# Self-attention scores as plain fp32 products by feature rows, with the mask from one table

## The diff under test

Queries and keys are now stored in plain fp32, one part each, with the features in their own order, and the row stage no longer makes the rest parts. Pairs of batches are loaded with the 512 features on 4 x 128 partitions, into four buffers. The scores of a head are a plain fp32 product over its 32 feature rows; the four heads of one such step lie in four row groups of the array and write four banks. The mask is added by one fp32r product over two rows per quarter, 400 columns wide, from a table for all batches that is loaded once into two rows of each row group. The copies of thirds are gone. The mixing goes round the quarters of the output partitions, where it went through one quarter after another. The order of the work on TensorE, VectorE and ScalarE in a batch changes, and the loops over batches are written out. The core of the diff:

```diff
-        self.q_stack = m.sb("q_stack0", [SCORE_ROWS, H, 2 * QR], F32R)
-        self.k_stack = m.sb("k_stack0", [SCORE_ROWS, H, 2 * S], F32R)
-        second = m.sb("q_stack1", [P, H * 2 * QR], F32R), m.sb("k_stack1", [P, H * 2 * S], F32R)
-        self.q_second, self.k_second = [t[0:SCORE_ROWS, :].rearrange("p (h n) -> p h n", h=H) for t in second]
-        self.parts = [f32(t[:, 0:3 * KT * 2 * P]).rearrange("p (a k n) -> p a k n", a=3, k=KT) for t in second]
-        self.unit_column, self.gate = m.sb("unit_column", [STACK, 1]), m.sb("gate", [P, 1])
+        self.q_pair = [m.sb(f"q_pair{i}", [P, KT, 2 * QR]) for i in range(PAIR_BUFS)]
+        self.k_pair = [m.sb(f"k_pair{i}", [P, KT, 2 * S]) for i in range(PAIR_BUFS)]
+        table_space = m.sb("table_space", [P, B * TW], F32R)
+        self.table_rows = table_space[:].rearrange("p (b n) -> p b n", b=B)
+        size = 3 * KT * 2 * P
+        self.parts = [f32(table_space[:, i * size:(i + 1) * size]).rearrange("p (a k n) -> p a k n", a=3, k=KT)
+                      for i in range(2)]
+        self.unit_column, self.gate = m.sb("unit_column", [P, 1]), m.sb("gate", [P, 1])
...
-def load_stacks(engine, qk_parts, q_stack, k_stack, first, landed, whole=True):
-    for stack, at, places in ((q_stack, SIDE, ((0, 0, 2), (2, 0, 1))), (k_stack, 0, ((1, 2, 2), (0, 2, 1)))):
-        for place, part, parts in places if whole else places[:1]:
-            src = qk_parts[part:part + parts].rearrange("a (d h) n -> (a d) h n", h=H)
-            engine.dma_start(f32(stack[place * HD:(place + parts) * HD, :, at:at + 2 * S]),
-                             src[:, :, bass.ds(first * S, 2 * S)]).then_inc(landed, 16)
-def load_tables(engine, table_dram, q_stack, k_stack, first, landed):
-    for odd in range(2):
-        of_batch = table_dram[bass.ds(first + odd, 1)].rearrange("a r n -> r a n")
-        at = QUERIES_AT + odd * SIDE
-        engine.dma_start(f32(k_stack[STACK:SCORE_ROWS, :, odd * S:(odd + 1) * S]),
-                         repeated(of_batch[:, :, 0:S], 1, H)).then_inc(landed, 16)
-        engine.dma_start(f32(q_stack[STACK:SCORE_ROWS, :, odd * QR:(odd + 1) * QR]),
-                         repeated(of_batch[:, :, at:at + QR], 1, H)).then_inc(landed, 16)
-def copy_registers(pool, q_stack, unit_column, copies_done):
-    unit = repeated(repeated(unit_column[:].unsqueeze(2), 1, H), 2, REG)
+def load_pair_of_batches(engine, qk_turned, begin, u):
+    buf = u % PAIR_BUFS
+    for n, (pair, at) in enumerate(((begin.q_pair[buf], SIDE), (begin.k_pair[buf], 0))):
+        src = qk_turned[n].rearrange("(k p) n -> p k n", p=P)
+        engine.dma_start(pair[:, :, at:at + 2 * S], src[:, :, u * 2 * S:(u + 1) * 2 * S]).then_inc(begin.pair_in[buf], 16)
+def load_tables(engine, table_dram, begin):
+    for j in range(HPT):
+        engine.dma_start(f32(begin.table_rows[j * HD:j * HD + 2, :, :]), table_dram.rearrange("b a n -> a b n")
+                         ).then_inc(begin.table_in, 16)
+def copy_registers(pool, begin, u):
+    q_pair = begin.q_pair[u % PAIR_BUFS]
+    unit = repeated(repeated(begin.unit_column[:].unsqueeze(2), 1, KT), 2, REG)
+    pool.wait_ge(begin.pair_in[u % PAIR_BUFS], 16 * PAIR_LOADS * (u // PAIR_BUFS + 1))
     for to, at in ((0, SIDE), (2 * QR - SIDE, SIDE + S)):
-        rows = q_stack[0:STACK, :, at:at + REG]
-        pool.tensor_tensor(q_stack[0:STACK, :, to:to + REG], rows, unit, ALU.mult).then_inc(copies_done, 1)
+        pool.tensor_tensor(q_pair[:, :, to:to + REG], q_pair[:, :, at:at + REG], unit, ALU.mult
+                           ).then_inc(begin.copies_done, 1)
...
-                sp.wait_ge(qk_hi_done, 2 * t + 2)
-                sp.wait_ge(qk_lo_done, 2 * t + 2)
+                sp.wait_ge(qk_copied, 2 * t + 2)
                 for n in range(2):
-                    for part, tile in enumerate((qk_hi[u % 2][n], qk_lo[u % 2][n])):
-                        dst = qk_parts[2 * n + part].rearrange("(k p) n -> p k n", p=P)
-                        sp.dma_start(dst[:, :, u * 2 * P:u * 2 * P + width], f32(tile[:, :, 0:width])
-                                     ).then_inc(qk_stored[u % 2], 16)
+                    dst = qk_parts[n].rearrange("(k p) n -> p k n", p=P)
+                    sp.dma_start(dst[:, :, u * 2 * P:u * 2 * P + width], qk_t[u % 2][n][:, :, 0:width]
+                                 ).then_inc(qk_stored[u % 2], 16)
...
-                act.activation(by_depth(qk_rows[:, 0, :]), by_head(product[0][:]), ACT.Copy).then_inc(q_out, 1)
+                act.activation(qk_rows[:, 0, :], product[0][:], ACT.Copy).then_inc(q_out, 1)
...
+                    act.activation(qk_t[u % 2][n][:, :, half(t)], turned_qk[n][:], ACT.Copy, scale=scale).then_inc(qk_copied, 1)
...
-                for n, scale in enumerate((-LOGIT_SCALE, 1.0)):
-                    dve.wait_ge(qk_hi_done, 2 * t + n + 1)
-                    dve.scalar_tensor_tensor(qk_lo[u % 2][n][:, :, half(t)], turned_qk[n][:], scale,
-                                             qk_hi[u % 2][n][:, :, half(t)], ALU.mult, ALU.subtract).then_inc(qk_lo_done, 1)
...
-            def exponentials(b, odd, j):
+                mixed = out_bank[b % 2][:, 0:KT * QR].rearrange("p (k q) -> p k q", k=KT)
+                act.activation(ot_hi[:], mixed[:, :, rows:rows + S], ACT.Copy).then_inc(ot_hi_done, 1)
+            def exponentials(b, j):
                 act.wait_ge(shift_done, b * HPT + j + 1)
+                if b:
+                    act.wait_ge(p_turned, (b - 1) * HPT + j + 1)
                 for k in range(KT):
                     at = j * KT + k
                     last = act.activation(prob[:, j, k, :], scores[0:QR, j, k * S:(k + 1) * S], ACT.Exp,
-                                          bias=shift[:, at:at + 1], scale=-1.0, accum_out=total[odd][:, at:at + 1])
+                                          bias=shift[:, at:at + 1], scale=-1.0, accum_out=total[b % 2][:, at:at + 1])
                 last.then_inc(exp_done, 1)
-            def copy_third(buf, before, n):
-                act.wait_ge(pair_in[buf], pair_landed(buf, before))
-                heads = slice(n * HPT, (n + 1) * HPT)
-                act.activation(q_stack[buf][2 * HD:3 * HD, heads, SIDE:SIDE + 2 * S],
-                               f32(q_stack[buf][0:HD, heads, SIDE:SIDE + 2 * S]), ACT.Copy).then_inc(q_third, 1)
-            def body(b, i, deep, pair, before, last, u, more=True):
-                odd = i % 2
-                if before:
-                    high_part(b - 1, 1 - odd)
-                buf, turns, pieces = thirds_in(i, before, more)
-                half = len(pieces) // 2
-                if not last:
-                    exponentials(b + 1, 1 - odd, 0)
-                    exponentials(b + 1, 1 - odd, 1)
-                for n in pieces[:half]:
-                    copy_third(buf, u + turns, n)
-                if not last:
-                    exponentials(b + 1, 1 - odd, 2)
-                    exponentials(b + 1, 1 - odd, 3)
-                for n in pieces[half:]:
-                    copy_third(buf, u + turns, n)
-                if not before:
-                    act.wait_ge(shared.raw_in[3], 16)
-                    act.activation(w_hi[:], raw, ACT.Copy).then_inc(w_split, 1)
...
+            for b in range(B):
+                if b + 1 < B:
+                    exponentials(b + 1, 0)
+                if b:
+                    high_part(b - 1)
+                if b + 1 < B:
+                    for j in range(1, HPT):
+                        exponentials(b + 1, j)
+                if b == 0:
+                    split_weights()
...
+                more = b + 1 < B
+                if more:
+                    shift_of(b + 1, 0)
+                if b:
+                    fold_registers(b - 1)
+                turn_back(b, 0)
+                if more:
+                    shift_of(b + 1, 1)
+                if b:
+                    split_mix(b - 1)
+                turn_back(b, 1)
+                if more:
+                    invert(b + 1, 0)
+                turn_back(b, 2)
+                if more:
+                    shift_of(b + 1, 2)
+                    shift_of(b + 1, 3)
+                turn_back(b, 3)
+                if more:
+                    invert(b + 1, 1)
+                if b:
+                    result(b - 1)
+                if more:
+                    invert(b + 1, 2)
+                    invert(b + 1, 3)
...
+            def score(b, banks):
+                u, odd = divmod(b, 2)
+                q, k_rows = q_pair[u % PAIR_BUFS], k_pair[u % PAIR_BUFS]
+                queries_at = QUERIES_AT + odd * SIDE
+                if banks[0] == 0:
+                    pe.wait_ge(table_in, 16 * HPT)
+                    pe.wait_ge(pair_in[u % PAIR_BUFS], 16 * PAIR_LOADS * (u // PAIR_BUFS + 1))
+                    pe.wait_ge(copies_done, 2 * u + 2)
+                if b:
+                    pe.wait_ge(exp_done, (b - 1) * HPT + banks[-1] + 1)
```

(231 more changed lines are left out.)

199 lines of the change are left out of this document (49 added, 150 removed).

## The program it belongs to

```
qkv = (x @ W_qkv).reshape(Bx, Nx, 3, H, D)          # Bx 32, Nx 100, H 16, D 32
q, k, v = (qkv[:, :, 0], qkv[:, :, 1], qkv[:, :, 2])
...
sim = (qg_n[None, None] * q_n).sum(-1).mean(-1)      # q_n: queries from token 5 (REG) on
sim = (sim - sim.min()) / (sim.max() - sim.min())
pos = sim > 0.9
logits = jnp.einsum('bqhd,bkhd->bhqk', q * scale, k)
def masked_attn(tok_mask):
    key_mask = jnp.concatenate([jnp.ones((Bx, REG), bool), tok_mask], axis=1)
    l = jnp.where(key_mask[:, None, None, :], logits, -jnp.inf)
    a = jax.nn.softmax(l, axis=-1)
    return jnp.einsum('bhqk,bkhd->bqhd', a, v)
x_pos = masked_attn(pos)
x_neg = masked_attn(~pos)
reg_out = (x_pos[:, :REG] + x_neg[:, :REG]) * 0.5
tok_out = jnp.where(pos[:, :, None, None], x_pos[:, REG:], x_neg[:, REG:])
out = jnp.concatenate([reg_out, tok_out], axis=1).reshape(Bx, Nx, Cx)
return out @ W_proj + b_proj
```

## Where the time went without the edit

| | value |
|---|---|
| median of three runs | 2549.43 us (2546.49 to 2551.34) |
| profiled execution | 2558.12 us, its span 2556.3 us |
| TensorE busy over the span | 2458.9 us (96%) |
| VectorE busy | 1833.8 us (72%) |
| ScalarE busy | 1375.4 us (54%) |
| GpSimd busy | 509.9 us (20%) |
| first scores of the self stage | at 2262.9 us of the span |
| moved by DMA | 369.16 MB, mean 144 GB/s |

### Profiler output for the unedited kernel

The page is one execution under the profiler, slowest core; times in us unless marked ns, Lnnn a source line. Parts: engine busy times, 40 slices in busy tenths (PEclk is TensorE's granted clock), DMA queues, the critical chain, the costliest instruction groups (busy, mean ns, idle before and its releaser), DMA issues. The chain is left out here.

```text
span 2556.3 us, 47641 instructions
## 1 busy us (share of the span) xinstructions
PE 2458.9 (96%) x17128; PEld 2210.8 (86%) x17128; DVE 1833.8 (72%) x3050; ACT 1375.4 (54%) x3052; POOL 509.9 (20%) x412
## 2 busy tenths in 40 slices
PE   7999999999999999999999999999968999979998
PEld 6889999999999999999999999999966878867787
DVE  7567777777777777777777777777757656657886
ACT  3355555555555555555555555555543434458996
POOL 0311111111111111111111111111114433324553
PEclk9999999999999999999999999999958999979999
DMA  7645554555554555554555554555548999988772
GB/s 222 207 120 132 130 136 112 131 128 131 127 136 114 129 130 128 134 130 116 127 132 129 130 129 121 128 130 129 125 110 165 226 227 212 172 194 177 179 174 68
DMA packets 310584, 369.16 MB, mean 144 GB/s; under 512 B 125398, under 2 KB 217974, under 8 KB 310390
## 3 DMA queue, kind: packets, MB, share of 16 engines
q1 hardware_dynamic: 308550, 365.01, 59.4%
q10 hardware_dynamic: 1840, 1.49, 0.2%
HBM read 151.83 MB, written 72.57 MB: 88 GB/s over the span
## 5 line engine op out<-in xcount | busy, mean ns | idle before, releaser
L740 DVE TENSOR_TENSOR c_parted<-c_prob,c_parted 128x600 fp32r<-128x600 f32 x512 | 400.7, 783 | 365.6 <-ACT c_prob L686 365.6
L864 PE MATMUL c_mix<-c_parted,c_v 120*66 120x200 f32 (+1 forms) x3072 | 549.4, 272 | 0.7 <-DVE c_parted L740 0.6
L849 PEld LDWEIGHTS c_pair<-c_q_stack,c_k_stack 100*120 100x120 f32 (+1 forms) x3072 | 522.2, 187 | 8.3 <-ACT c_prob L686 3.2
L849 PE MATMUL c_pair<-c_q_stack,c_k_stack 100*120 100x100 f32 (+1 forms) x3072 | 524.6, 228 | 3.6 <-DVE c_parted L740 2.1
L682 ACT ACTIVATE c_parted<-c_pair 128x600 fp32r<-128x600 f32 x512 | 344.5, 673 | 285.5 <-PE c_pair L849 285.1
L726 DVE TENSOR_REDUCE c_peak<-c_pair 100x1 f32<-100x724 f32 x512 | 457.0, 908 | 54.9 <-PE c_pair L811 39.5
L864 PEld LDWEIGHTS c_mix<-c_parted,c_v 120*66 120x66 f32 (+1 forms) x3072 | 421.3, 141 | 3.1 <-DVE c_parted L740 0.9
L664 ACT ACTIVATE c_v<-c_work 120x512 fp32r<-120x512 f32 (+1 forms) x192 | 115.6, 602 | 442.4 <-PE c_work L91 442.4
L686 ACT ACTIVATE c_prob<-c_pair 128x600 f32<-128x600 f32 x512 | 341.7, 667 | 0.0
L617 POOL TENSOR_TENSOR c_ct_lo<-e_stage,c_ct_hi 128x722 fp32r<-128x722 f32 x64 | 111.9, 1749 | 746.6 <-ACT c_ct_hi L650 746.6
L811 PE MATMUL c_pair<-c_k_stack,c_q_stack 96*100 96x362 f32 x1024 | 254.2, 329 | 0.0
(11 more groups left out here) (212 smaller groups left out, 5336.4 us busy)
## 6 DMA issues: line engine op xcount, KB each, us to landing
c_k_stack<-c_k_hi SPq DMA_DIRECT2D x1024, 90.2 KB, 2.1
e_stage<-in_ctx SPq DMA_DIRECT2D x32, 1444.0 KB, 6.4
c_k_stack<-c_k_lo SPq DMA_DIRECT2D x512, 90.2 KB, 2.1
c_q_stack<-q_parts SPq DMA_DIRECT2D x192, 100.0 KB, 2.4
mix_parts<-w_mixed SPq DMA_DIRECT2D x64, 200.0 KB, 3.2
p_q_stack<-qk_parts SPq DMA_DIRECT2D x11, 800.0 KB
p_k_stack<-qk_parts SPq DMA_DIRECT2D x11, 800.0 KB
r_x_rows<-in_x SPq DMA_DIRECT2D x25, 256.0 KB, 11.0
```

Source lines behind the costliest of these rows:

```text
L740: dve.tensor_tensor(p[:, :, 1, :], prob[i % 2][:], p[:, :, 0, :], ALU.subtract).then_inc(p_lo_done, 1)
L849: return pe.matmul(pair[i % 2][0:r, t // (CT // 2), col:col + S], k_stack[:, i, c_cols(t)], q_stack[:, i, :], start=True, stop=True)
L864: return pe.matmul(mix[g % 2][0:VW, at * 2 * S:(at + 1) * 2 * S], v[0:r, t, i, :], parted[i % PR][0:r, t, :, :].rearrange("p a s -> p (a s)"),
```

## Timing with the edit

The kernel needs nearly the same time, 0.24% more.

| | before | after |
|---|---|---|
| median | 2551.36 us (15 runs, 2546.49 to 2555.55) | 2557.1 us (15 runs, 2554.08 to 2560.51) |
| ratio to before | | 1.0024 (95% interval 1.0016 to 1.0032) |
| profiled execution, its span | 2558.12 us, 2556.3 us | 2554.08 us, 2552.3 us |
| TensorE, VectorE, ScalarE busy | 2458.9, 1833.8, 1375.4 us | 2439.3, 1766.0, 1312.4 us |
| moved by DMA | 369.16 MB | 340.11 MB |

The kernel became slower by 0.24%; 2519 us was forecast.

The account below looks back on a forecast made before the run. TensorE was to bound the self stage at 7.1 us a batch, 7.4 with 0.3 idle, saving 28 us over 31 batches; with 2 us from the hand-over, 2549 - 30 = 2519 us, range 2488 to 2562.

Parts of the forecast that it names:

- the 7.4 us forecast: Self stage: a batch takes 7.4 us, TensorE's 7.1 plus 0.3 idle; 0.9 saved, 31 times, 28 us.
- ScalarE and VectorE would stop being the limit: Self stage: ScalarE falls from 7.5 to 5.8 us a batch, VectorE loses its key conversions, and TensorE decides at 7.1.
- the two thirds named: Self stage: two thirds of the bytes of each pair load were to go; no time was given for it.
- mixing records in different column groups overlap: Mixing in the self stage: its records overlap by about half, so 1.4 us a batch instead of 2.1.
- An overlap of about half: TensorE in the self stage: records in different row or column groups overlap by about half; scores 1.4 us, mixing 1.4.
- The first step that failed: Scores in the self stage: 1.4 us a batch by overlapping row groups, against 1.6 before and 2.9 one after another.
- the 66 ns taken from the mixing: Scores in the self stage: each record without overlap costs 66 ns, from the mixing's 2.1 us in 32 records.
- The second step that failed: Self stage: TensorE's 0.3 us of idle time a batch stays, since one ring still runs through single buffers.
- The third: Hand-over into the self stage: it gets shorter, which gains 2 us.
- The fourth: Stage before the self stage: limited by TensorE's unchanged work, so nothing taken from dropped subtractions and halved stores.
- the way to a slower kernel that was named: Self stage: groups don't overlap, scores cost 2.9 us or more, TensorE needs 9.3 a batch, about 2580 us; slower 0.20.

## Review

### Why the prediction was wrong

The prediction was 2519 us; the kernel takes 2557.1 us, 0.24% more than before, and the main cause is that a batch of the self stage, 8.30 us before, takes 8.49 us and not the 7.4 us forecast: the scores (0.62 us more) and TensorE's waits and switches (0.64 more) take back the 1.17 us that the mixing gains. That the measured time lies within the range of 2488 to 2562 us is owed to the width of the range.

That ScalarE and VectorE would stop being the limit and TensorE would set the pace was right in part: ScalarE's share of 100 us of the stage fell from 91% to 67%, and most of the chain of waits went over to TensorE, but a minimum (0.56 us) and a copy (0.60) of VectorE stand on it in every batch. Of the bytes of a pair's loads a half went (400 KB each for queries and keys instead of 800), and not the two thirds named; the sum didn't use it.

That mixing records in different column groups overlap was right, and priced too low: 1.4 us was forecast for the mixing, 0.87 measured, against 2.04 before. An overlap of about half, as the forecast put it, would have made about 1.05. With the old order of the mixing put back in the changed kernel the batch took 9.66 us, exactly 1.17 more. So this part of the change is worth 37 us, and the rest of it costs as much. The Trainium skill, "TensorE: Matmul & The Clock Gate", section "Measured speedup vs the span model", gives 2.38 times for three column groups at 512 columns; the 2.3 times of this trace, over four groups at 106 columns, is of that size.

The first step that failed is the scores: 1.4 us a batch was forecast, by an overlap of row groups of about half, and 2.20 us was measured, 0.62 more than before. The kernel has four row groups, but in every batch but the first it runs the scores two banks at a time, so only two groups are in turn. A record of 32 rows and 100 columns took 81 ns with one group after another (1.29 us for 16), 52 ns with two by turns and 27 ns with four (0.88 us for 32); so the 66 ns taken from the mixing for records without overlap was too low as well. The bank written alternates with the row group, and no run separates the two. With all four groups in one go, in the changed kernel with VectorE folding the registers ahead of the next minimum, masks and scores took 1.11 us and the batch fell from 8.22 to 7.74 us. The diff showed the banks by pairs, and the forecast took the four groups from the layout instead of from the order of issue. The Trainium skill, "TensorEngine Tiling (Array Packing)", section "Theoretical Speedup", gives up to 4 times for a dimension of 32; this case shows 3.0 with four groups and 1.6 with two.

The second step that failed is the idle time: TensorE's 0.3 us a batch was to stay, and waits and switches became 1.08 us, from 0.44 read off the old timeline. In the new order TensorE issues the transposes of a batch right behind each other through two banks, so the third stands until VectorE has copied the first, and VectorE first takes a minimum and folds the registers of the batch before. With the folding moved ahead of the minimum (and the high part ahead of the exponentials) that wait went from 0.70 to 0.42 us, the batch from 8.49 to 8.22, and the kernel to 2545.1 us. This shows that the wait was on the path. The whole chain of it wasn't taken away, and in the run with four groups 0.6 of 1.09 us came back in such waits, so the ring is the limit as much as the work.

The third is the ends of the stage, for which 2 us were to be gained. The hand-over grew from 6.8 to 14.7 us, as the last of the four loads of the whole mask table landed 12.07 us after its issue, where a small one of before took 3.01. With the tables of the first two batches loaded by themselves the hand-over was 4.9 us and the kernel took 2544.67 us, about 12 us less. Why the table is slow is argued, not shown: toward its end (2258 to 2260 us) 51 GB/s flow, at a share of 0.13 of the 16 DMA engines, about two of them. The Trainium skill, "DMA: Bandwidth & Descriptors", section "Why a DMA increments its semaphore by 16 and not by 1", says that the number of engines of a transfer is the largest up to 16 that divides the outermost size on both sides, here 2 rows; the low share agrees, and no run loaded the table over more than 2 rows.

The fourth is the stage before, from which nothing was taken because TensorE was thought to be limited there by its own work. From its first product to the store of the mask tables it took 311.5 to 311.8 us in the six traces with the change, and 316.7 and 321.3 in the two without. In the longer of these TensorE stood 4.24 us in one piece for VectorE, and 6.8 us at half the granted clock followed. VectorE itself had stood 9.95 us, up to about the landing of a load of rows of x that was 13 us on its way; such loads took 11.0 us in the median before and 5.7 after. So the transfers have a part in it. No run undid this part alone, so how much is the stores' and how much the dropped subtractions' stays open.

So the parts are large and cancel: the order of the mixing gives 37 us, the stage before 5 to 10 (from 311.5 to the two), and one batch of 16.0 us near the start of the old stage is gone, which is worth 8; the scores (0.62 us), the waits and switches (0.64) and the projection (0.11) cost 42 over 31 batches, the hand-over 8, a longer first batch (16.6 us from mixing to mixing, 14.1 before) 2.5, and one batch of 10.07 us at the lower clock 1.6. Single executions differ by 6 to 9 us, so the 6 us between the medians can't be split closer than this. That TensorE doesn't overlap at all, the way to a slower kernel that was named, is not what happened; its 2580 us also left out the 0.3 us of idle time a batch that the forecast kept, and with it comes to about 2590.

### What to carry to other kernels

Products in row groups overlap only as far as the order of issue alternates between groups: count the groups that are really in turn, not those of the layout. When the busiest engine of a tight loop is relieved, follow the new in-order chain through every single buffer before taking the old idle time over: here waits and switches, among them one of 0.7 us for another engine's copy that a reorder of that engine's work shortened, grew by 0.64 us a batch and ate more than half of the 1.17 that the mixing gained. Where a start waits for a load of everything, load what the first step needs by itself.

### What the runs showed of the hardware that was not expected

The granted clock fell inside the self stage, with a share of TensorE above 90% in the 100 us around. In the old kernel with the mixing round the quarters it went to 0.50 in nearly every second batch (7.15 and 9.82 us by turns), behind 2 us with 1.19 us busy, and a projection at the lower clock took 4.48 us instead of 2.92; the other 1.11 us of the long batch are waits at full clock. In the changed kernel it fell once, in a batch of 10.07 us, and with the scores bank by bank in most batches (mean clock 0.81 over 50 us, batches of 10.7 and 12.3 us beside 9.1). The changed kernel with 0.7 us of waiting in each batch otherwise stayed at full clock, and so did the run at 7.74 us a batch, apart from the first 23 to 29 us of the stage, which every trace shows at 0.50 behind a hand-over in which TensorE stands still. So the clock added more than 50 us to a run that was to show something else; a run's pace was therefore read from its batches at full clock.
